# Causal attention gated by a feed-forward block: the last pair's queries divided at 384, value projections 512 wide, and new orders of work

## What was changed

The last pair is cut at query 384 instead of 256. A `V` entry multiplies one tile of tokens with the value columns of two chunks (512 columns) instead of two tiles with one chunk's (256). The five `F` fillers go, and the first two products of `K.0.0` become an entry `KH` of their own. `RA`'s and `RB`'s semaphores are split by parity, so that `RA.6` may be issued ahead of `RB.5`. All five lists are new. The core of the diff:

```diff
@@ ORDER, the start and the end of the lists @@
-        "D.0 D.1 X.0 D.2 D.3 D.4 F.0 X.1 F.1 F.2 K.0.0 Q.0 W1.3 W1.2 V.0.2 B.0.0 B.0.1 W1.0 K.0.1 W1.1 K.2.1 K.1.1 V.1.3",
-        "B.0.2 B.0.3 F.3 K.1.0 V.0.1 Q.2 V.0.0 B.0.4 B.0.5 F.4 V.0.3 Q.1 W2 V.1.1 B.1.0 S.0.0 S.0.1 B.1.1 K.2.0 V.1.0",
...
-        "PV.4.3 PV.4.4 PV.4.5 B.7.4 S.6.0 S.6.1 S.6.2 B.7.5 PV.5.0 PV.5.1 PV.5.2 PV.5.3 PV.5.4 PV.5.5 S.6.3 S.6.4 S.6.5",
-        "S.7.0 S.7.1 S.7.2 S.7.3 L.5 PV.6.0 PV.6.1 PV.6.2 PV.6.3 PV.6.4 PV.6.5 L.6 S.7.4 S.7.5 PV.7.0 PV.7.1 PV.7.2",
-        "PV.7.3 LL.0 PV.7.4 PV.7.5 LL.1 O.0 O.1 O.2 O.3 O.4 O.5 O.6 LO.0 LO.1",
+        "D.0 X.0 D.1 D.2 D.3 D.4 X.1 KH K.0.0 Q.0 W1.1 B.0.0 B.0.1 W1.3 K.1.1 K.0.1 W1.0 V.0.2 B.0.2 B.0.3 K.2.0 W1.2",
+        "V.0.0 B.0.4 B.0.5 K.2.1 K.1.0 Q.1 Q.2 W2 B.1.0 S.0.0 S.0.1 B.1.1 V.0.5 V.0.6 B.1.2 S.0.2 S.0.3 S.0.4 B.1.3",
...
+        "B.7.2 S.6.0 S.6.1 S.6.2 B.7.3 PV.4.3 PV.4.4 PV.4.5 B.7.4 S.6.3 S.6.4 B.7.5 S.6.5 PV.5.0 PV.5.1 PV.5.2 PV.5.3",
+        "PV.5.4 PV.5.5 S.7.0 S.7.1 S.7.2 PV.6.0 PV.6.1 PV.6.2 PV.6.3 PV.6.4 PV.6.5 L.5 L.6 S.7.3 S.7.4 S.7.5 PV.7.0",
+        "PV.7.1 PV.7.2 PV.7.3 PV.7.4 PV.7.5 LL.0 LL.1 O.0 O.1 O.2 O.3 O.4 O.5 O.6 LO.0 LO.1",
@@ dve @@
-        "B.6.4 B.6.5 T.6 B.7.0 M.5.0 M.5.1 M.5.2 M.5.3 B.7.1 M.5.4 M.5.5 B.7.2 B.7.3 B.7.4 M.6.0 B.7.5 M.6.1 RR.3 M.6.2",
-        "T.7 M.6.3 M.6.4 M.6.5 RR.4 M.7.0 M.7.1 M.7.2 M.7.3 G RR.5 M.7.4 M.7.5 RR.6 LL.0 LZ.0 LL.1 LP LZ.1",
+        "B.7.4 M.6.1 RR.4 M.6.2 B.7.5 M.6.3 M.6.4 T.7 M.6.5 M.7.0 M.7.1 M.7.2 M.7.3 RR.5 RR.6 M.7.4 M.7.5 G LL.0 LZ.0",
+        "LL.1 LZ.1 LP LO.0 LO.1",
@@ pool @@
-        "A.6.4 A.6.5 A.7.1 A.7.2 A.7.3 Z.4 Z.5 Z.6",
+        "A.6.1 A.6.2 Z.3 A.6.3 A.6.4 A.6.5 Z.4 A.7.1 A.7.2 A.7.3 Z.5 Z.6",
@@ sp @@
-        "RA.0 RB.0 RC.0 RA.1 RB.1 RC.1 RA.2 RB.2 RC.2 RA.3 RB.3 RC.3 RA.4 RB.4 RC.4 RA.5 RB.5 RC.5 RA.6 RB.6 RC.6",
+        "RA.0 RB.0 RA.1 RC.0 RB.1 RA.2 RC.1 RA.3 RB.2 RB.3 RC.2 RA.4 RC.3 RB.4 RC.4 RA.5 RA.6 RB.5 RC.5 RB.6 RC.6",
@@ the cut of the last pair @@
+        ENDS = [slice(0, CUT), slice(CUT, OWN)]
+        WIDE = [part.stop - part.start for part in ENDS]
         LAST = PAIRS - 1
-        FIRST_HALF_SLOTS = next(s for s in range(NS) if SLOTS[s][0][0][0] * STEP >= HALF)
+        ADDED = 4
+        SLOTS_OF = [next(s for s in range(NS) if SLOTS[s][0][-1][0] * STEP >= CUT - STEP) + 1, NS]
@@ K.0.0 in two entries @@
+                if e[0] == "KH":
+                    pe.wait_ge(first_hi, 1)
+                    pe.wait_ge(x_hi, 1)
+                    project_hi(("K", 0, 0), 0, 0, xh[:, 0:BANK])
@@ value projections @@
-                    out = bank_of(e)
-                    for k in (0, 1):
-                        tok = slice((2 * i + k) * P, (2 * i + k + 1) * P)
-                        dst = out[:, k * CHUNK:(k + 1) * CHUNK]
-                        mm(dst, xh[:, tok], w_hi[:, r, VALUES], start=True, stop=False)
-                        mm(dst, xh[:, tok], w_lo[:, r, VALUES], start=False, stop=False)
-                        last = mm(dst, xl[:, tok], w_hi[:, r, VALUES], start=False, stop=True)
-                    last.then_inc(proj_full, 1)
+                    out = bank_of(e)[:, :].rearrange("p (k f) -> p k f", k=2)
+                    tok, both = slice(i * P, (i + 1) * P), slice(2 * r, 2 * r + 2)
+                    mm(out, xh[:, tok], w_hi[:, both, VALUES], start=True, stop=False)
+                    mm(out, xh[:, tok], w_lo[:, both, VALUES], start=False, stop=False)
+                    mm(out, xl[:, tok], w_hi[:, both, VALUES], start=False, stop=True).then_inc(proj_full, 1)
@@ sums of the last pair (LL) @@
-                        last = mm(last_bank[i][lo_half(h), 0:HALF], ones[:, :],
-                                  acc[LAST % 2][:, h, i * HALF:(i + 1) * HALF], start=True, stop=(i == 0))
-                    if i:
-                        pe.wait_ge(masked, PAIRS * NS)
-                        for s in range(FIRST_HALF_SLOTS, NS):
-...
+                        mm(last_bank[i][lo_half(h), 0:WIDE[i]], ones[:, :], acc[LAST % 2][:, h, ENDS[i]],
+                           start=True, stop=False)
+                    pe.wait_ge(masked, LAST * NS + SLOTS_OF[i])
+                    for s in range(ADDED, SLOTS_OF[i]):
+                        for j, col in SLOTS[s][0]:
+                            q0, q1 = max(STEP * j, ENDS[i].start), ENDS[i].stop
+...
```

More of the change, by code:

```diff
@@ L104, in attention_gated_by_ffn @@
     SCALE = DH ** -0.5
+    CUT = 384
     assert D == P and OWN == BANK and 2 * DH == P and STEP * 2 == P and SCALE == 0.125
@@ L146, in attention_gated_by_ffn @@
     entry, free_pairs, in_pair, before = {}, [0, 1, 2], {}, {}
-    for at, e in enumerate(order_pe):
+    banked = [("K", 0, 0) if e[0] == "KH" else e for e in order_pe]
+    for at, e in enumerate(banked):
         if e in entry or (e[0] not in ("X", "K", "Q", "V", "W1", "W2", "L", "S", "B", "O") and e != ("PV", PAIRS - 1, 0)):
@@ L150, in attention_gated_by_ffn @@
         members = [e]
-        if e in halves and order_pe[at + 1] in halves:
-            members = [e, order_pe[at + 1]]
+        if e in halves and banked[at + 1] in halves:
+            members = [e, banked[at + 1]]
         if e[0] in ("O", "PV"):
@@ L169, in attention_gated_by_ffn @@
         if e[0] in ("K", "Q", "V"):
-            first_of.setdefault(("w", e[1] if e[0] == "V" else e[1] // 2), e)
+            for chunk in ((2 * e[1], 2 * e[1] + 1) if e[0] == "V" else (e[1] // 2,)):
+                first_of.setdefault(("w", chunk), e)
         if e[0] == "K":
@@ L195, in attention_gated_by_ffn @@
         acc = [sb(f"acc{i}", [P, 2, OWN]) for i in (0, 1)]
-        vals = [sb(f"vals{i}", [P, TILES, CHUNK]) for i in (0, 1)]
+        vals = sb("vals", [P, 3, TILES, CHUNK])
+        HOME = [0, 1, 0, 2]
         w_hi = sb("w_hi", [P, CHUNKS, 3 * CHUNK], F32R)
@@ L298, in attention_gated_by_ffn @@
         summing = sem("summing")
-        r_out = sem("r_out")
+        r_out = [sem(f"r_out{i}") for i in (0, 1)]
         r_in = [sem(f"r_in{i}") for i in (0, 1)]
-        sums_in = sem("sums_in")
+        sums_in = [sem(f"sums_in{i}") for i in (0, 1)]
         recip_done = sem("recip_done")
@@ L324, in attention_gated_by_ffn @@
         last_z = [z_ps, end[:, 1, :]]
-        def bank_queries(p):
-            return HALF if p == LAST else OWN
         def sums_of(p, j):
             if p < LAST:
-                return [(z_ps, STEP * j, OWN, j == TILES - 1)]
-            first = [(last_z[0], STEP * j, HALF, STEP * (j + 1) == HALF)] if STEP * j < HALF else []
-            return first + [(last_z[1], max(STEP * j, HALF), OWN, j == TILES - 1)]
+                return [(z_ps, STEP * j, STEP * j, OWN, j == TILES - 1)]
+            return [(last_z[i], max(STEP * j, part.start) - part.start, max(STEP * j, part.start), part.stop,
+                     STEP * (j + 1) == part.stop) for i, part in enumerate(ENDS) if STEP * j < part.stop]
         def bank_of(e):
@@ L382, in _ @@
                     sp.wait_ge(sums_free, p + 1)
-                    sp.dma_start(recip[p % 2][:, :], sums_wide[p % 2][0:P:32, :]).then_inc(sums_in, 16)
+                    sp.dma_start(recip[p % 2][:, :], sums_wide[p % 2][0:P:32, :])\
+                      .then_inc(sums_in[p % 2], 16)
                 if e[0] == "RB":
@@ L386, in _ @@
                     sp.wait_ge(recip_done, p + 1)
+                    if p >= 2:
+                        sp.wait_ge(r_in[p % 2], 32 * (p // 2))
                     sp.dma_start(recip_rows[p % 2].rearrange("h (m c) -> (h m) c", m=P // 2), recip[p % 2][:, :])\
-                      .then_inc(r_out, 16)
+                      .then_inc(r_out[p % 2], 16)
                 if e[0] == "RC":
                     p = e[1]
-                    sp.wait_ge(r_out, 16 * (p + 1))
+                    sp.wait_ge(r_out[p % 2], 16 * (p // 2 + 1))
                     if p < 2:
@@ L401, in _ @@
                 sp.wait_ge(fin_chain, 2 * i + 2)
-                half = slice(i * HALF, (i + 1) * HALF)
+                half = ENDS[i]
                 sp.dma_start(out_t[:, half], sig[:, half]).then_inc(out_done, 16)
@@ L475, in claim, with project_hi @@
                     pe.wait_ge(*freed(earlier))
-            def project(e, r, col, hi, lo, blocks):
+            def project_hi(e, r, col, hi):
                 claim(e)
-                out = bank_of(e)
                 cols = slice(col, col + P)
-                mm(out[:, :], w_hi[:, r, cols], hi, start=True, stop=False)
+                mm(bank_of(e)[:, :], w_hi[:, r, cols], hi, start=True, stop=False)
                 if e[1] == 0:
@@ L485, in project @@
                     pe.wait_ge(w_lo_done[r], 1)
-                mm(out[:, :], w_lo[:, r, cols], hi, start=False, stop=False)
+                mm(bank_of(e)[:, :], w_lo[:, r, cols], hi, start=False, stop=False)
+            def project(e, r, col, hi, lo, blocks):
+                if e != ("K", 0, 0):
+                    project_hi(e, r, col, hi)
+                out = bank_of(e)
```

(76 more changed lines are left out.)

## What the kernel has to compute

```python
xn = layernorm(x)                                  # x is (4, 1024, 128)
k, q, v = per-head projections of xn               # 16 heads of 64
scores  = causal(k . q) / 8 ; attn = softmax(scores)
s = (v . attn) projected back to 128 by W_O
h = relu(xn @ W1 + b1) ; g = silu(h @ W2 + b2)     # hidden width 512
out = x + s * g
```

## Where the time went without the edit

| what | value |
|---|---|
| time, median of 3 | 153.78 us (153.38 to 154.61) |
| the profiled execution, its span on the slowest core | 153.85 us, 152.0 us |
| granted clock of the cores | 0.994 to 1.0 |
| TensorE busy, 15 to 140 us of core 7 | 124.7 of 125.0 us |
| TensorE busy, 140 to 152 us | 7.77 of 12.0 us |
| GpSimd busy, 110 to 130 us | 18.76 of 20.0 us |
| second transposition (`X.1`) starts | 9.33 us |
| sums of pair 6 copied; `RA.6` issued | 132.38 to 132.77 us; 136.45 us |
| `G`: first and third operation beside its reciprocal | 1.15 and 0.69 us, from 128.48 to 133.75 us |
| `RR.5` | 133.66 us |
| reciprocals of the last pair's halves | 1.71 us at 139.82, 1.75 us at 141.90 |
| the first six `O` | 5.42 us from 140.36 us |
| first matmul of `O.6`, TensorE idle before it | 146.50 us, 0.72 us |
| `LP`, two VectorE operations | 0.69 us each, at 145.91 and 146.64 us |
| last four VectorE operations (256 wide) | 0.42 to 0.43 us each, 148.17 to 149.84 us |

### One profiled run, no edit

One profiled execution on the slowest core, in us unless ns is written; L12 is line 12 of the kernel. 1 busy time (PEld: TensorE's weight loads), 2 busy tenths in 40 slices (PEclk: granted clock), 3 DMA queues, 4 the chain that ended last, 5 costly groups with the idle time before them and its releaser, 6 DMA issues.

```text
span 151.8 us, 3260 instructions; the slowest of 8 cores (150.9 to 152.0 us)
## 1 busy us (share of the span) xinstructions
PE 145.5 (96%) x1188; PEld 104.1 (69%) x1188; DVE 107.5 (71%) x285; ACT 98.6 (65%) x189; POOL 88.7 (58%) x87
## 2 busy tenths in 40 slices
PE   6998999999999999999999999999999999999981
PEld 4886887576857667873777679884768596586440
DVE  1864798169799874998895877589786524953743
ACT  3397768985794898698455976597688799050000
POOL 7347000000399699207996797099999999995330
PEclk9999999999999999999999999999999999999998
DMA  4998100000000000000010012002000031104202
GB/s 144 178 284 284 51 0 6 2 0 0 4 0 0 4 0 0 4 0 1 24 51 4 1 43 33 0 18 52 8 0 0 5 70 40 36 1 71 69 2 69
DMA packets 5371, 5.93 MB, mean 39 GB/s; under 512 B 2412, under 2 KB 3436, under 8 KB 5356
## 3 DMA queue, kind: packets, MB, share of 16 engines
q1 hardware_dynamic: 5068, 5.47, 14.2%
q10 hardware_dynamic: 288, 0.26, 0.5%
HBM read 5.41 MB, written 0.29 MB: 38 GB/s over the span
## 4 chain that ended last, share of the span: by engine, by line
PE 61%; POOL 24%; DMA 6%; issue 3%; DVE 2%; SPq 2%; ACT 1%; POOLq 0%; DVEq 0%; ACTq 0%
POOL acc L458 16%; PE pair L610 16%; PE z_ps L626 11%; PE pair L585 7%; DMA early<-wqkv 6%; POOL acc L452 5%; PE pair L481 4%; PE pair L648 4%; PE pair L486 3%; PE pair L490 3%; PE pair L572 2%; PE pair L550 2%; POOL early L466 2%; PE pair L551 2%; PE pair L552 2%
## 5 line engine op out<-in xcount | busy, mean ns | idle before, releaser
L458 POOL TENSOR_TENSOR acc<-acc,prob 128x768 f32<-128x768 f32 (+5 forms) x44 | 52.5, 1193 | 6.1 <-DVE prob L915 1.1
L765 ACT ACTIVATE prob<-pair 128x896 f32<-128x896 f32 (+4 forms) x48 | 37.2, 812 | 14.7 <-PE pair L610 14.1
L626 PE MATMUL z_ps<-prob,vals 128*64 128x256 f32 (+7 forms) x240 | 32.5, 406 | 0.0
L626 PEld LDWEIGHTS z_ps<-prob,vals 128*64 128x64 f32 x240 | 15.2, 136 | 15.1 <-issue 10.2
L451 POOL COPY acc<-prob 128x128 f32<-128x128 f32 x8 | 2.3, 290 | 39.4 <-DVE prob L915 30.6
L897 DVE TENSOR_REDUCE part_max<-pair 128x2 f32<-128x1024 f32 x16 | 19.4, 1223 | 6.7 <-PE pair L585 6.4
L915 DVE SCALAR_TENSOR_TENSOR prob<-prob,seen_ps 128x128 f32<-128x128 f32 (+1 forms) x56 | 15.4, 298 | 10.2 <-ACT prob L765 10.2
L890 DVE CUSTOM_DVE_ANT_0 pair<-pair,consts_sb,part_max 128x256 f32<-128x256 f32 (+1 forms) x32 | 18.4, 623 | 4.4 <-PE pair L585 4.4
L686 ACT ACTIVATE less_max<-turned 4x128 fp32r<-4x128 f32 x64 | 19.6, 306 | 1.8 <-DVE turned L970 1.0
L610 PE MATMUL pair<-q_hi,k_hi 64*128 64x448 f32 (+7 forms) x128 | 20.5, 313 | 0.0
L610 PE MATMUL pair<-q_hi,k_lo 64*128 64x448 f32 (+7 forms) x128 | 20.4, 311 | 0.0
(11 more groups left out here) (103 smaller groups left out, 254.0 us busy)
## 6 DMA issues: line engine op xcount, KB each, us to landing
tokens<-recip_rows SPq DMA_DIRECT2D x14, 128.0 KB, 3.1
early<-wqkv SPq DMA_DIRECT2D x3, 384.0 KB, 9.2
wo_sb<-wo SPq DMA_DIRECT2D x1, 512.0 KB, 8.2
tokens<-x ACTq DMA_DIRECT2D x2, 128.0 KB, 3.0
tokens<-x SPq DMA_DIRECT2D x2, 128.0 KB, 2.8
early<-w SPq DMA_DIRECT2D x1, 256.0 KB, 5.7
early<-wqkv SPq DMA_DIRECT2D x1, 256.0 KB, 6.4
w_sb<-w SPq DMA_DIRECT2D x1, 256.0 KB, 8.6
```

What stands on the lines that cost most here:

```text
L458: nc.gpsimd.tensor_tensor(a[:, :, q0:OWN], a[:, :, q0:OWN], prob[:, slot % RING, :, col:col + queries_of(j)], ALU.add)\
L626: last = mm(bank[lo_half(h), q0 % bank_queries(p):q0 % bank_queries(p) + q1 - q0], vals[(p // 2) % 2][:, j, (p % 2) * P + h * DH:(p % 2) * ...
L765: nc.scalar.activation(prob[:, slot % RING, :, 0:width], pair_of(e)[:, :, 0:width], ACT.Exp)\
```

## A guess before measuring

TensorE was taken to bound the kernel up to about 140 us, then a chain over several engines; 153.8 - 1.1 - 0.4 = 152.3 us, taken as 152.2 us, with a range of 150.7 to 154.1 us.

## Timing with the edit

The edit saved 1.2% of the run time.

The changed kernel takes 151.97 us (median of 4 runs, 151.77 to 152.04). The ratio to the kernel before is 0.9879, with a 95% interval of 0.9847 to 0.9911: about 1.8 us, or 1.2%, faster. The time is that of the slowest of the 8 cores; the median of all cores' spans in all runs fell from 151.0 to 149.5 us. Some executions ran in a slower state (a die at a lower clock, or over 1.5% above the fastest), and all times, ranges and ratios here are of the others.

What follows compares the result with a forecast made beforehand.

Steps and rivals of the forecast that it cites:

- Wider value products: Ahead of the tail on TensorE: 96 narrow value products (11.5 us) become 48 wide ones (11.0 us), 0.5 us less.
- Fewer fillers: Ahead of the tail on TensorE: F.3 and F.4 save 0.7 us together, F.0 to F.2, where it waits for x, 0.2 us.
- "I count 1.1 us" ahead of the tail: TensorE's work before the tail: savings of 1.4 us if the new lists keep it fed, counted as 1.1 us.
- VectorE would replace the transfers as what bounds the tail: Tail: RA.6 lands near 136 us, G ends near 142.3, and VectorE's remaining work ends at 149.6 us, against 149.84 before.
- The tail's own gain: Tail: TensorE's 0.7 us idle before O.6 goes; the tail gains about 0.2 to 0.5 us, entered as 0.4 us.
- The way to 155.0 us: Tail, strongest way to slower: RR.5 and RR.6 transfers land 2 to 3 us late, delaying PV.7.4 and VectorE's tail behind G.

## Afterwards

### Why the forecast held, and where its steps missed

The forecast was 152.2 us; the kernel takes 151.97 us, 1.2% less than before. The main cause: TensorE, which bounds the kernel up to the last 10 us, does less work, and part of what it saves reaches the end. From start to start, the fillers had taken 1.7 us and the value products fell from 12.8 to 11.8 us, 2.7 us in all. Averaged over the cores, the last group of output products starts 1.4 us earlier (138.7 against 140.1 us) and the end comes 1.8 us earlier. How much comes through depends on the lists: with the lists of before under the changed code, where two value entries had to move back, the kernel took 157.04 us (ratio 1.0226), slower than before. About 1.2 us of that was a late transfer that the old order does not explain.

- **Wider value products, forecast 0.5 us.** With 256-wide products put back alone the first output product came 0.5 us later (139.2 against 138.7), the median core took 0.5 us longer, and the kernel took 152.91 us, ratio 0.9946 against 0.9879. The term was right.
- **Fewer fillers, forecast 0.9 us, counted as a gain by itself.** That it is a gain by itself is the first step that failed. Left out of the kernel before, alone, they made it slower (154.75 us, ratio 1.0061). There TensorE waited 0.35 us where the last filler had stood, and GpSimd waited 1.5 us for a scale factor whose write to memory took 2.9 us instead of 1.5, because a 16 KB instruction fetch had moved onto it. With that one GpSimd entry two places later the ratio was 1.0005: no loss, and no gain that can be measured. The size was too large as well. The two late fillers were priced at 0.7 us, by their distance from start to start; put back under the new lists they cost 0.34 us by the first transposed scores, so only half of their time shows. All five together delayed the first output product by 0.6 us on average: by 0.3 us on seven cores, and by 2.8 us on one that had started late for a reason that is open.
- **"I count 1.1 us" ahead of the tail.** It was 1.4. Put back one at a time, the value width accounts for 0.5 of it and the fillers for 0.3 to 0.6; the remaining 0.3 to 0.6 is by subtraction, 0.1 of it the chance landing of x and the rest the order's. The new lists with both put back were not run.
- **VectorE would replace the transfers as what bounds the tail.** This step failed. I let the sums of pair 6 be issued near 133 us and land near 136; they were issued at 131.65 and inverted at 133.5. For the transfer I had taken the 3.25 us between issue and use of the kernel before, where it stood behind two wide reads; issued ahead of them it took 1.8. So the gate's arithmetic ended at 139.7 instead of 142.3, VectorE was done with the last pair at 143.9 and waited 0.87 us for TensorE. TensorE's output products set the tail.
- **The tail's own gain, forecast 0.4 us.** From the first output product to the end it went from 9.1 to 8.7 us. That the size agrees is luck, since the cause was another. The forecast removed the 0.72 us for which TensorE had waited before pair 6's output product; that wait stood on the slowest core only. On the other seven cores TensorE waited 0.53 to 0.65 us just before the last output product, for a multiplication that VectorE's list placed behind the two operations on all other pairs' output (LP). The new list places it ahead, the wait is gone, and from pair 6's output product to the end these cores take 3.5 us instead of 3.8. This is read from the traces; it was not tried alone.
- **The place of pair 6's transfer and reciprocal.** With the old issue order, the reciprocal behind the gate's arithmetic, and the old order of the last multiplication, all three, the kernel took 155.27 us, ratio 1.011. TensorE then waited 0.95 to 2.07 us before pair 6's output product. On three cores its granted clock fell after such a wait (to 0.55 on the slowest core), which cost the slowest core another 1.5 us. The reciprocal ran the moment the gate's arithmetic ended, so its place in VectorE's list held it at the end, and not its transfer; which of the three edits cost how much is open.
- **The cut at 384.** With 256 put back the kernel took 152.13 us (ratio 0.9916, interval overlapping) and the average starts in the tail stayed within 0.1 us. It is no part of the gain that can be shown.
- **The way to 155.0 us,** late transfers ahead of the last masks, did not come in the changed kernel. Its neighbour did: late small transfers cost 0.6% without the fillers, and a part of the 1.2% with fillers put back.

What stays open: the order's own share; the late start of one core with the fillers put back; and how much of the slowdown under the old lists came from two value entries that had to stand later.

### What to carry to other kernels

Where every engine works through a fixed list, work taken from the bounding engine is worth nothing until the lists let it through: put a part back under the new order and leave it out under the old one before giving it a price. Small transfers through memory that a busy engine's list waits for need slack of their own, here a scaling entry two places later or an issue ahead of the wide reads; a time of 1.4 us for such a transfer is the undisturbed case. A change in the number of instructions can move an instruction fetch onto such a transfer, so a difference below 1% may be a collision and not the edit. And where the time is that of the slowest of eight cores, look at the median core too: the fillers put back cost it 0.6 us, and the kernel 1.8.

### What the runs showed of the hardware

- **Instruction fetches collide with small transfers.** One packet of 16 KB takes 0.9 to 1.4 us in nearly all cases. The 144 packets of a 4 KB write start 0.8 to 1.0 us after its issue. In five kernels a fetch that began 0.4 to 1.4 us after the issue held 9 of them back until it had ended, and the write landed 2.5 to 3.5 us after its issue, on all 8 cores. A fetch that began at the issue or up to 0.5 us behind it cost less (2.0 to 2.6 us, pair 3 of the changed kernel), and with no fetch near, it took 1.38 to 1.72 us. The fetch's start does not decide it alone: in the changed kernel one began 1.2 to 1.4 us after the issue of pair 5's write, when all 144 packets had moved, and the write took 1.4 us. The Trainium skill, Runtime: NRT & Kernel Launch, section "Instruction fetch mechanics", says that instructions are refilled in 16 KiB blocks by the sequencer's own queue and that the cost is mostly hidden. The traces agree on the block; TensorE was not seen waiting for one, and the cost fell on the other transfer.
- **VectorE waits for GpSimd on additions and products of two operands in SBUF.** VectorE's 128x512 operation takes 0.69 us alone. Started while a GpSimd operation ran, it took 1.00 to 1.75 us (the gate's last product on the eight cores of the changed kernel), ending about 0.5 us after GpSimd's. The Trainium skill, SBUF — State Buffer, section "SBUF: two separate sides", calls the shared port pair an exclusive lock held for the whole instruction; the traces agree for VectorE's side.
- **The clock at the end.** After 2.07 us without work TensorE's granted clock was 0.55 for the next 3.7 us, near the lower of its two levels (1.2 GHz). On the same kernel's other cores it fell after 1.98 and 1.95 us and did not after 1.88 us. After an idle time of 1.41 us at the same place, in the kernel with the old lists, it stayed at 1.00.
